# Feed-forward input matmuls as 64-row pairs, values in groups of four batches, in an attention and feed-forward layer on eight cores

### Which function is being tuned?

```python
xn = layernorm(x)                        # x: (2, 4096, 2048), no scale or shift
# attention: 32 query heads, 8 key/value heads, head size 64
Q, K = rope(heads(xn @ Wq.T + bq), heads(xn @ Wk.T + bk))
V = heads(xn @ Wv.T + bv)                # K, V repeated for 4 query heads each
w = softmax(Q @ K^T / 8)                 # over all 4096 keys, no mask
attn = (w @ V) @ Wo.T + bo
# feed-forward, hidden size 8192
ffn = (silu(xn @ w_gate.T) * (xn @ w_up.T)) @ w_down.T
out = x + attn + ffn
```

### Which lines change?

The feed-forward chains of gate and up run side by side: each step is a pair of 64-row matmuls, gate on one half of the rows and up on the other; after 16 steps the two swap halves for 16 more. A chain pair (32 steps) is spread over four batches in six parts, one behind each score pair from the third on. The value matmuls of four batches run together behind the second score pair. There are five `ptab` buffers; 8 instead of 7 of 32 key tiles of a unit are summed on TensorE; the copy of bank 4 moves from VectorE to ScalarE; the halves are made at the end of a unit, and the division at the start of the next.

```diff
-NPT = 4
-SPLIT = 6
+NPT = 5
+VGRP = 4
+SPLITS = (0, 0, 5, 10, 16, 21, 26, 32)
...
+ON_PE = {(1, 1), (2, 1), (3, 1), (7, 1), (11, 1), (14, 1), (15, 0), (15, 1)}
+FIRST_PE = min(ON_PE)
...
-    return u == 1 and b % 2 == 1 and b % 16 != 1
+    return (b % 16, u) in ON_PE
...
-        def scores(b):
-            j, h, cc = b // 32, (b // 16) % 2, b % 16
-            for u in range(2):
...
+        def scores(b, u):
+            j, h, c = b // 32, (b // 16) % 2, 2 * (b % 16) + u
+            if b > 0:
+                t.wait_ge(ac_exp, 2 * (b - 1) + u + 1)
+            for hh in range(2):
+                r = 64 * hh
+                mm = t.matmul(bank(2 * u + hh), kt(j // 4)[r:r + 64, 128 * c:128 * (c + 1)],
+                              qa[r:r + 64, TOK * j + TW * h:TOK * j + TW * (h + 1)], start=True, stop=True)
+            mm.then_inc(pe_s, 1)
...
-        def ffn_in(x, lo, hi):
-            k, up = x // 2, x % 2
+        def ffn_in(k, lo, hi):
+
+
             hc, th = k // 2, k % 2
-            wi = NQC + 2 * hc + up
+            wi = NQC + 2 * hc
             if lo == 0:
-                t.wait_ge(d_w[wi % RING], 16 * (wi // RING + 1))
+                for w in (wi, wi + 1):
+                    t.wait_ge(d_w[w % RING], 16 * (w // RING + 1))
                 if k > 0:
-                    t.wait_ge(ve_gt if up else ve_s2, k)
-            for dc in range(lo, hi):
-                mm = t.matmul(bank(6 + up), wslot(wi)[:, 128 * dc:128 * (dc + 1)],
-                              xn[:, 8192 * th + TW * dc:8192 * th + TW * (dc + 1)],
-                              start=(dc == 0), stop=(dc == NDC - 1))
+                    t.wait_ge(ve_s2, k)
+                    t.wait_ge(ve_gt, k)
+            if lo == NDC:
+                t.wait_ge(pe_half, k + 1)
+            for step in range(lo, hi):
+                dc = step % NDC
+                for up in range(2):
+                    r = 64 * (up ^ (step // NDC))
+                    mm = t.matmul(bank(6 + up), wslot(wi + up)[r:r + 64, 128 * dc:128 * (dc + 1)],
+                                  xn[r:r + 64, 8192 * th + TW * dc:8192 * th + TW * (dc + 1)],
+                                  start=(step == 0), stop=(step == 2 * NDC - 1))
             if hi == NDC:
-                mm.then_inc(pe_u if up else pe_g, 1)
+                mm.then_inc(pe_half, 1)
+            if hi == 2 * NDC:
+                mm.then_inc(pe_u, 1)
...
-        for b in range(0, NBATCH, 2):
-            scores(b)
-            if b % 16 == 2 and b > 2:
-                denominators(b // 16 - 1)
-            if b > 0:
-                values(b - 2)
-                values(b - 1)
-            ffn_in(b // 2, 0, SPLIT)
-            scores(b + 1)
-            ffn_in(b // 2, SPLIT, NDC)
+        for b in range(0, NBATCH, VGRP):
+            for e in range(2 * VGRP):
+                scores(b + e // 2, e % 2)
+                if e == 1 and b > 0:
+                    for late in range(VGRP):
+                        values(b - VGRP + late)
+                    if b % 16 == 0:
+                        denominators(b // 16 - 1)
+                if e >= 2:
+                    ffn_in(b // VGRP, SPLITS[e - 1], SPLITS[e])
...
-        for b in range(0, NBATCH, 2):
-            x, m = b // 2, b // 16 - 1
-            if x % 2 == 1:
-                gate(x // 2)
-            elif x > 0:
-                gated(x // 2 - 1)
+        for b in range(0, NBATCH, VGRP):
+            k, m = b // VGRP, b // 16 - 1
+            if k > 0:
+                gate(k - 1)
+                gated(k - 1)
             if b % 16 == 0 and b > 0:
-                halves(m)
-                drain(m)
-            if b % 16 == 2 and b > 16:
                 normal(m)
-            add(b)
-            add(b + 1)
+            for e in range(VGRP):
+                add(b + e)
+            if b % 16 == 12:
+                halves(m + 1)
...
+        def drain(m):
+            s.wait_ge(pe_av, 16 * (m + 1))
+            if m > 0:
+                s.wait_ge(ve_at, m)
+            s.copy(avs[:, :], bank(4)).then_inc(ac_dr, 1)
+
...
-            if b % 4 == 1:
+            if b % 4 == 3:
                 k = b // 4
-                s.wait_ge(pe_g, k + 1)
+                s.wait_ge(pe_u, k + 1)
                 if k > 0:
-                    s.wait_ge(ve_s2, k)
+                    s.wait_ge(ve_gt, k)
                 s.activation(th_sb[:, :], bank(6), AF.Tanh, scale=0.5).then_inc(ac_th, 1)
+            if b % 16 == 0 and b > 0:
+                drain(b // 16 - 1)
+        drain(2 * NPAIR - 1)
```

More of the change, by code:

```diff
@@ L96 @@
 C_BANKS = [0, 2, 6, 4]
+ON_PE = {(1, 1), (2, 1), (3, 1), (7, 1), (11, 1), (14, 1), (15, 0), (15, 1)}
+FIRST_PE = min(ON_PE)
 def _on_pe(b, u):
-    return u == 1 and b % 2 == 1 and b % 16 != 1
+    return (b % 16, u) in ON_PE
 def _adds(b):
-    per = [1 if c == 0 else 2 - _on_pe(c, 1) for c in range(16)]
+    per = [1 if c == 0 else 2 - _on_pe(c, 0) - _on_pe(c, 1) for c in range(16)]
     return sum(per) * (b // 16) + sum(per[:b % 16 + 1])
@@ L193, in build_nc @@
     th_sb = sbB("th_sb", (128, TW), F32)
-    s2_sb = sbB("s2_sb", (128, TW), F32)
     gst = sbB("gst", (128, 2 * TOK), BF16)
     avs = sbB("avs", (128, TW), F32)
-    rec = sbB("rec", (128, TW), F32)
     acc = sbB("acc", (128, 2 * TW), F32)
-    dhi = sbB("dhi", (128, 2 * TW), BF16)
-    dlo = sbB("dlo", (128, 2 * TW), BF16)
+    dhl = sbB("dhl", (128, 4 * TW), BF16)
     esB.close()
+    s2_sb = th_sb
+    dhi, dlo = dhl[:, 0:2 * TW], dhl[:, 2 * TW:4 * TW]
+    rec = dhi.bitcast(F32)
     esC = ExitStack()
@@ L252, in build_nc @@
     pe_t, pe_p, pe_rot, pe_nm, pe_v = sem("pe_t"), sem("pe_p"), sem("pe_rot"), sem("pe_nm"), sem("pe_v")
-    pe_s, pe_av, pe_g, pe_u = sem("pe_s"), sem("pe_av"), sem("pe_g"), sem("pe_u")
+    pe_s, pe_av, pe_u, pe_half = sem("pe_s"), sem("pe_av"), sem("pe_u"), sem("pe_half")
     pe_c, pe_o = sem("pe_c"), sem("pe_o")
@@ L260, in build_nc @@
     ve_b, ve_nb = sem("ve_b"), sem("ve_nb")
-    ve_s2, ve_gt, ve_dr, ve_rec, ve_at, ve_o = (sem("ve_s2"), sem("ve_gt"), sem("ve_dr"), sem("ve_rec"),
+    ve_s2, ve_gt, ac_dr, ve_rec, ve_at, ve_o = (sem("ve_s2"), sem("ve_gt"), sem("ac_dr"), sem("ve_rec"),
                                                 sem("ve_at"), sem("ve_o"))
@@ L351, in tensor_body @@
         rotate(NPROJ - 1)
-        def scores(b):
-            j, h, cc = b // 32, (b // 16) % 2, b % 16
-            for u in range(2):
-                c = 2 * cc + u
-                if b > 0:
[L358 to L363, removed]
+        def scores(b, u):
[7 more added lines that the diff above has]
+            mm.then_inc(pe_s, 1)
         def values(b):
@@ L367, in values @@
             if cc == 0 and b > 0:
-                t.wait_ge(ve_dr, b // 16)
+                t.wait_ge(ac_dr, b // 16)
             t.wait_ge(ac_exp, 2 * b + 2)
@@ L378, in values @@
                 if _on_pe(b, u):
-                    if cc == 3 and b > 16:
+                    if (cc, u) == FIRST_PE and b > 16:
                         t.wait_ge(ve_rec, b // 16)
@@ L384, in values @@
                                       ptab[:, o + TW * hh:o + TW * (hh + 1)],
-                                      start=cc == 3, stop=False, tile_position=(0, r), skip_group_check=True)
+                                      start=(cc, u) == FIRST_PE, stop=False, tile_position=(0, r), skip_group_check=True)
             mm.then_inc(pe_av, 1)
@@ L418, in tensor_body @@
         t.wait_ge(ve_red, NPROJ)
-        for b in range(0, NBATCH, 2):
-            scores(b)
-            if b % 16 == 2 and b > 2:
-                denominators(b // 16 - 1)
-            if b > 0:
-                values(b - 2)
-                values(b - 1)
-            ffn_in(b // 2, 0, SPLIT)
-            scores(b + 1)
-            ffn_in(b // 2, SPLIT, NDC)
+        for b in range(0, NBATCH, VGRP):
[8 more added lines that the diff above has]
+                    ffn_in(b // VGRP, SPLITS[e - 1], SPLITS[e])
         t.wait_ge(ac_exp, 2 * NBATCH)
-        values(NBATCH - 2)
-        values(NBATCH - 1)
+        for late in range(VGRP):
+            values(NBATCH - VGRP + late)
         done = [0] * NQC
@@ L442, in tensor_body @@
                 if oc == 3:
-                    t.wait_ge(ve_dr, 2 * NPAIR)
+                    t.wait_ge(ac_dr, 2 * NPAIR)
                     t.wait_ge(ve_rec, 2 * NPAIR)
@@ L601, in add @@
                         v.wait_ge(ve_lo, b // 16)
+                        v.wait_ge(ve_hi, b // 16)
                     before = ptab[:, o - 1024:o]
@@ L610, in halves @@
             if m > 0:
-                v.wait_ge(pe_den, m)
+                v.wait_ge(ve_at, m)
             v.tensor_copy(dhi[:, :], acc[:, :]).then_inc(ve_hi, 1)
@@ L614, in halves @@
             v.tensor_tensor(dlo[:, :], acc[:, :], dhi[:, :], ALU.subtract).then_inc(ve_lo, 1)
[L616 to L620, removed]
         def normal(m):
@@ L628, in normal @@
             v.wait_ge(ve_rec, m + 1)
-            v.wait_ge(ve_dr, m + 1)
```

(25 more changed lines are left out.)

### What did one profiled run look like?

The page is one execution under the profiler, slowest core; times in us unless marked ns, Lnnn a source line. Parts: engine busy times, 40 slices in busy tenths (PEclk is TensorE's granted clock), DMA queues, the critical chain, the costliest instruction groups (busy, mean ns, idle before and its releaser), DMA issues.

```text
span 2553.1 us, 40834 instructions; the slowest of 8 cores (2550.4 to 2553.1 us)
## 1 busy us (share of the span) xinstructions
PE 2494.9 (98%) x13536; PEld 1007.1 (39%) x13536; DVE 1578.2 (62%) x1671; ACT 1388.4 (54%) x1476; POOL 135.2 (5%) x255
## 2 busy tenths in 40 slices
PE   5799999999999999999999999999999999999999
PEld 3345444333333333333333333333333444444444
DVE  2566466688888888888888888888888300000000
ACT  3667533677777777777777777777777100000000
POOL 1000000000000000000000000000000000000000
PEclk9999999999999999999999999999999999999999
DMA  8455234222233233223233222223222765555552
GB/s 209 140 149 155 61 44 71 37 49 49 41 62 56 52 61 56 49 46 50 43 58 58 49 44 50 45 56 63 46 43 50 179 142 109 108 111 112 108 106 51
DMA packets 56490, 195.78 MB, mean 77 GB/s; under 512 B 7008, under 2 KB 7136, under 8 KB 52192
## 3 DMA queue, kind: packets, MB, share of 16 engines
q0 software_dynamic: 35120, 126.04, 30.3%
q1 hardware_dynamic: 21168, 67.14, 7.9%
HBM read 298.21 MB, written 16.78 MB: 123 GB/s over the span
## 4 chain that ended last, share of the span: by engine, by line
PE 97%; ACT 1%; issue 1%; DVE 1%; DMA 0%; DVEq 0%; SPq 0%; ACTq 0%
PE ps L408 37%; PE ps L462 22%; PE ps L361 11%; PE ps L376 10%; PE ps L287 8%; PE ps L325 5%; PE ps L383 2%; PE ps L279 1%; PE ps L395 1%; ACT xn L688 1%; PE ps L296 1%; PE ps L301 0%; DVE st_sb L481 0%; DMA xs<-x_n 0%; PE ps L327 0%
## 5 line engine op out<-in xcount | busy, mean ns | idle before, releaser
L752 ACT ACTIVATE ptab<-ps,negb_sb 128x1024 bf16<-128x1024 f32 x1024 | 1084.4, 1111 | 340.6 <-PE ps L361 337.4
L605 DVE TENSOR_TENSOR acc<-acc,ptab 128x1024 f32<-128x1024 f32 x736 | 901.2, 1224 | 181.6 <-ACT ptab L752 144.8
L408 PE MATMUL ps<-xn,ring 128*128 128x512 bf16 x4096 | 975.4, 381 | 0.0
L408 PEld LDWEIGHTS ps<-xn,ring 128*128 128x128 bf16 x4096 | 359.1, 98 | 577.9 <-issue 216.2
L659 DVE SCALAR_TENSOR_TENSOR out_sb<-ps,bo_sb,xr_sb 128x512 f32<-128x512 f32 x32 | 22.6, 746 | 520.2 <-PE ps L462 520.2
L361 PE MATMUL ps<-qa,kv 64*128 64x512 bf16 x2048 | 311.6, 382 | 3.4 <-DVE ncol L514 2.2
L376 PE MATMUL ps<-ptab,kv 128*64 128x512 bf16 x2048 | 269.1, 384 | 0.1
L462 PE MATMUL ps<-kv,ring 128*128 128x512 bf16 x1024 | 226.4, 379 | 0.0
L361 PEld LDWEIGHTS ps<-qa,kv 64*128 64x128 bf16 x2048 | 71.3, 93 | 223.0 <-issue 223.0
L376 PEld LDWEIGHTS ps<-ptab,kv 128*64 128x64 bf16 x2048 | 96.8, 109 | 143.0 <-issue 84.1
L462 PEld LDWEIGHTS ps<-kv,ring 128*128 128x128 bf16 x1024 | 100.1, 98 | 121.0 <-issue 0.4
(11 more groups left out here) (76 smaller groups left out, 1412.1 us busy)
## 6 DMA issues: line engine op xcount, KB each, us to landing
xs<-x_n SPq DMA_DIRECT2D x32, 1024.0 KB, 6.7
ring<-wg_t POOLq DMA_DIRECT2D x64, 512.0 KB, 5.6
ring<-wu_t POOLq DMA_DIRECT2D x64, 512.0 KB, 6.5
ring<-wd_t POOLq DMA_DIRECT2D x64, 512.0 KB, 5.7
ring<-wq_t POOLq DMA_DIRECT2D x16, 512.0 KB, 6.1
spill<-gst SPq DMA_DIRECT2D x32, 256.0 KB, 6.6
ring<-wo_t POOLq DMA_DIRECT2D x16, 512.0 KB, 8.2
xr_sb<-xr_t SPq DMA_DIRECT2D x16, 512.0 KB, 8.4
```

The source lines that it names most:

```text
L408: mm = t.matmul(bank(6 + up), wslot(wi)[:, 128 * dc:128 * (dc + 1)], xn[:, 8192 * th + TW * dc:8192 * th + TW * (dc + 1)], start=(dc == 0) ...
L605: v.tensor_tensor(acc[:, :], before, ptab[:, o:o + 1024], ALU.add).then_inc(ve_ad, 1)
L752: s.activation(ptab[:, o:o + 1024], ps[:, 1024 * u:1024 * (u + 1)], AF.Exp, bias=negb_sb[:, :], scale=0.125).then_inc(ac_exp, 1)
```

### How fast was the old version?

| | before |
|---|---|
| profiled execution, device time | 2554.68 us |
| its span, slowest core | 2553.1 us |
| timed runs, median (lowest to highest) | 2794.61 us (2555.23 to 2836.3) |
| granted TensorE clock, mean of a core | 0.995 to 0.996 |
| TensorE matmul (PE) busy | 2494.9 us, 98% |
| VectorE (DVE) busy | 1578.2 us, 62% |
| ScalarE (ACT) busy | 1388.4 us, 54% |
| feed-forward input matmuls, L408 | 4096, chain share 37% |
| exponential, L752 | 1024, mean 1111 ns |
| sum on VectorE, L605 | 736 of one form, mean 1224 ns |
| reciprocal, L627 | 32, mean 3351 ns |

### Faster or slower?

Change in run time: -2.7%.

| | before | after |
|---|---|---|
| device time, undisturbed | 2555 us | 2486 us |
| ratio, 95% interval | | 0.9732 (0.9717 to 0.9748) |
| unit of 16 batches, start to start of the sum's closing matmuls | 47.75 us | 45.53 us |
| PE busy in 200 us of the stage | 200.00 | 200.00 |

The kernel became 2.7% faster: 69 us, where 100 us were forecast. All of it lies in the attention stage: a unit of 16 batches is 2.22 us shorter, and there are 32 of them, 71 us.

A forecast was written before the change was run, and what follows sets the result against it. TensorE was taken to bound the attention stage, where the change acts. From 2555 us, 108 us of saving came off and 8 us for waits and the tail were added: 2455 us, range 2430 to 2505.

The forecast's parts named there:

- the saving by itself: Attention stage: four batches take 10.98 us instead of 11.83 on average, saving 0.85 us in each of 128 groups, 108 us.
- the number of changes of tile shape on TensorE: Attention stage: each change behind a run costs about 0.11 us; after, two changes per four batches, 0.23 us.
- a 64-row pair fills one slot: TensorE, attention stage: a 64-row pair takes one slot, 0.215 us like a full matmul; four batches need 50 slots, 10.75 us.
- a slower rate of their own (2710 us): Attention stage: 40 pairs cost 0.05 us more each, group 13.1 us, kernel about 2710; any slower result had chance 0.07.
- bound by issue (2490 us): Milder form of slow 64-row pairs on TensorE: 0.111 us per matmul, kernel 2490 us; no chance of its own given.
- the 8 us for waits and the tail: Added to the time: some microseconds of VectorE waits, another few at the chain halves, last stage's front perhaps 2 us later.
- "some microseconds" for VectorE: Attention stage: VectorE over 90% busy, reciprocal in one lump with the gates behind it; some microseconds of waits allowed.
- "another few" for the wait between the two halves: Feed-forward chain: the wait between its two halves mostly hides behind a score pair, leaving another few microseconds.

### Why was the prediction right, and where 31 us went?

The forecast was 2455 us, the kernel took 2486 us. It is faster as forecast, and by the mechanism forecast. The allowance for waits was too small by 25 us, and the saving by itself was too large by 6 to 7 us.

**The main cause of the gain is the number of changes of tile shape on TensorE, and that was forecast.** Before, four batches had ten changes between full-row feed-forward matmuls, 64-row score pairs and 64-column value pairs; after, they have two. With only the feed-forward matmuls put back to full rows, in the new order, there are fourteen, and the kernel took 2616.0 us, 2.4% more than the kernel before. A version with row pairs in which TensorE meets neither of the two waits named below took 2453.6 us (half of the input dimension is left out of it). The 162.4 us between these two make 0.106 us per change; read from the timeline of before it was 0.11. The price holds for the kernel before as well. It has four changes per group and one ones pair per unit fewer than the version with full rows in the new order, which would make 61.2 us, and 60.8 us were measured. Eight fewer changes in each of 128 groups are worth 8 x 128 x 0.106 = 108.5 us. The Trainium skill, "TensorEngine Tiling (Array Packing)", under "Tiling Modes", says that a change of the tiling mode drains TensorE, and one of the tile alone does not. The traces do not show a drain as such, but they agree on where the price falls: 64-row score pairs follow 64-row feed-forward pairs at the plain 0.215 us, and every change between modes costs about 0.1.

**That a 64-row pair fills one slot was right.** A slot is the 0.215 us from one full matmul to the next. Five pairs take 1.08 us in a long stream. The fear that pairs would have a slower rate of their own (2710 us), or be bound by issue (2490 us), is out. The first has a slip in its sum, 10.98 + 40 x 0.05 = 12.98 us for a group and not 13.1, which does not touch the 2710 us. The second is close to the measured time by accident: without the two waits the same pairs run at 2453.6 us.

**The step that failed is the 8 us for waits and the tail.** It was called "some microseconds" for VectorE and "another few" for the wait between the two halves of a chain. Two waits measured 32.8 us together:

- The swap. When gate and up exchange row halves, TensorE waits until its own first half is in the banks. One score pair of 0.215 us stands between, and it does not hide the wait: 0.095 us stay in the timeline. Without the exchange and its wait (half of the input dimension left out) the kernel took 2471.1 us, 15.4 us less. That the wait costs this and not the exchange of rows is read from the trace, where the second half starts loading 0.12 us after the first ends; the two were not separated. The Trainium skill, "TensorEngine Tiling (Array Packing)", under "Restrictions and Gotchas", says that different row tiles cannot access one PSUM bank at the same time and software must see to it; no run here let them meet, so no number here bears on that rule.
- The second score pair of a group, which has no feed-forward part ahead of it. It waits about 0.15 us for the last exponential of the group before. This wait was not in the prediction at all. Cutting the parts so that seven steps and not six stand ahead of the two pairs, in a kernel that still computes the whole layer, gave 2468.4 us, 18.1 us less.

With both taken out the kernel took 2453.6 us.

**The saving was a little smaller too.** The forecast had 0.85 us in each of 128 groups, 108 us, with the additional ones pair of a unit already taken off. Measured without the two waits it is 101.6 us (2555.2 - 2453.6), which is 108.5 - 6.9 for the ones pairs (32 x 0.215). The balance is 2555.2 - 108.5 + 6.9 + 32.8 = 2486.4 us.

**VectorE was the wrong suspect.** It was forecast above 90% busy with the reciprocal in one lump. It was at 86%, and TensorE did not wait for it: the view of waits names 0.7 us on ScalarE and none on VectorE, and where VectorE frees the banks of gate and up, the first part of a group starts 0.23 us after its score pair, where the parts without such a wait start 0.21 to 0.22 us after theirs. The other engine that held TensorE was ScalarE, by latency: it has a sixth of its time free, and still one exponential per group came 0.15 us late.

**The values in groups of four do more than the forecast counted.** By changes of shape alone, blocks of four instead of two save two changes per group. With row pairs, but blocks of two in three of four groups, the kernel took 2539.9 us: 53 us over the changed kernel, where the changes are 20 us, and only 15 us under the kernel before. The rest is waits. In two of the four groups of a unit TensorE waited 0.2 us for an exponential and 0.4 to 0.5 us for the banks of gate and up, 43 us in all; about 9 us came back, as the additional blocks hide the wait at the swap. The block of four fills the time in which ScalarE and VectorE make tanh and the two products. So row pairs without the larger blocks bring far less than the count of changes says. What the fifth buffer and the copy on ScalarE bring by themselves was not measured; in the kernel with full rows and everything else new, the count of changes and ones pairs leaves nothing for them (61.2 against 60.8 us).

### What carries over to other kernels?

When TensorE has no gap, count its changes of tile shape: write a group's matmuls as slots, subtract them from the start-to-start time, and divide the rest by the boundaries. Splitting full matmuls into pairs of the neighbours' shape can then pay although it doubles the instructions. When an order is compressed this way, list for each wait what stood ahead of it before and after: two waits of 0.1 to 0.15 us, repeated 128 times, took back 33 of 102 us, and one slot moved ahead of the waiting pair gave 18 us. Do not read a full busy time (200.00 us of 200 here, with and without the waits) as an absence of waits where the recorded duration of an instruction, 0.38 us, is longer than its slot of 0.215 us.

### What did the runs show of the hardware?

- A change between full-row, 64-row and 64-column matmuls of 512 columns costs 0.106 us on average at a granted clock of 1.0 (162.4 us over 1536 changes). Single ones in the timelines are 0.10 to 0.13 us, whichever pair of shapes it is.
- TensorE's wait on its own finished half costs 0.095 us in the timeline even with a score pair between. Removed together with the exchange of rows it gave 15.4 us over the kernel, 0.12 us per group.
- Twice the number of feed-forward matmuls and weight loads (8192 of each instead of 4096) cost nothing by themselves: ten of 64 rows take 1.08 us to the next start, five of 128 rows 1.19 us with one change of 0.106 us in it.
